# Choosing an expert's tokens: one sorted list per expert on 64 partitions, or four short sorted lists merged on 128

## The chip, the cores and the metric

The kernel runs on one core of a Trainium2 chip. The metric is the device time of one execution in microseconds (us), the median of several runs. The engines are called by the names that the profile uses: PE (TensorE, the matmuls), PEld (its weight loads), DVE (VectorE), ACT (ScalarE), POOL (GpSimd) and SP (SyncE, which issues the transfers here). They run their own instruction streams and meet only at semaphores.

## What is computed

The reference is a two-layer transformer on 8 sequences of 256 tokens with 128 features: a linear attention, a mixture of experts in which each expert chooses its tokens, a softmax attention with low-rank keys and values, and a second mixture of experts. The change is in the first mixture. Cut to what matters:

```python
gate_scores = softmax(x @ w_gate_w + w_gate_b)            # 8 experts
mask        = one_hot(top_k(gate_scores, 2)).sum(-2)
masked      = gate_scores * mask
route       = masked / (masked.sum(axis=0) + EPS) * capacity   # sum over sequences
_, seq_ids  = top_k(route by (expert, sequence), K)       # K = 256 // 2 = 128
h = gelu(x[seq_ids] @ W1[e] + b1[e])
o = h @ W2[e] + b2[e]                                     # added back at seq_ids
```

So for each of the 64 pairs of a sequence and an expert, the 128 tokens with the largest route value out of 256 are chosen. Many route values are exactly zero (a token that did not choose the expert); among equals, the token with the lower number goes first.

## The kernel before, in words

The program has four stages, each written once for every engine. A first loop (`chunks`) does the linear attention for 16 blocks of 128 tokens. Then a middle part does the gate and the choice of tokens and, beside it, other work that needs no choice. Then 64 steps (`a_steps`) of the second attention follow, two heads of one sequence each, on which the second layer's expert stage is built. The order on each engine is the order in which the code of that engine is written; nothing reorders it.

The middle part is what the change touches. It has these pieces.

- **Gate, on DVE.** L899 to L923 turn the gate's logits into `route`, 128 tokens on the partitions, for both halves of the 256 tokens. `s2_rt` counts the two writes of `route`.
- **Turn, on PE.** L1395 transposes the two halves into PSUM bank 2, pairs (64) on partitions and tokens (256) in a row; `s2_rT` tells DVE.
- **Choice, on DVE.** L927 copies the 64x256 values. Then 16 rounds: `max` (L930) finds the eight largest in each row, `match_replace` (L931) overwrites exactly those with -1. Each instruction waits for the one before. After 16 rounds the 128 chosen have the value -1, and L932 and L933 write the 0/1 masks `selb` (bf16) and `self32`; `s2_sb` and `s2_sel` tell the others.
- **Hidden layer, PE and ACT.** `hidden0(b)` (L1367) multiplies sequence b by the first expert weights into PSUM bank b % 2, and `gelu(b)` (L600) on ACT evaluates it. `hidden0(b)` waits until `gelu(b-2)` is done.
- **Folded attention weights, PE, ACT, POOL.** `multiplied(i)` (L1379), i from 0 to 7, makes one eighth of the products of the second attention's weights: four matmuls that contract over one head of 64 rows, even parts over rows 0 to 63 (`e` = 0) into bank 7, odd parts over rows 64 to 127 (`e` = 1) into bank 6. `made_high(i)` (L609, L610) on ACT copies the result twice out of PSUM (as `made32` and rounded, `A_hi` or `N_hi`), and `made_low(i)` (L414) on POOL subtracts one from the other (`A_lo`, `N_lo`). `made_high(i)` waits for `made_low(i-2)`, as `made32` has two buffers.
- **`keep_awake(bank, n)`** (L1283): n matmuls whose result nobody reads, which keep PE active while it has nothing else.
- **After the choice.** PE spreads the mask over the hidden units (`spread`, L1410), DVE multiplies it into the hidden layer (L940), PE multiplies by the second weights (`outputs0`, L1427) and adds the chosen experts' constants (`constants`, L1417, 16 matmuls in all), DVE adds to `X` and takes the moments (L946, L786 to L791), POOL takes the root (`root("s3", ...)`, L340), DVE normalises (L797), PE turns sequence 0 (`turn_s3`, L1206), ACT and DVE make its rounded and low parts (L628, L960). With these, and with all of `m_lo` (the eight `made_low`), the attention's first projection (L275 to L277) starts.

On POOL the order is: two `made_low`, a memset and a product that lay out the constants `b2b`, six `made_low`, a small memset of `u129`, the root, and then the attention's steps.

## Time and profile before

| | |
|---|---|
| time of the kernel, median of 3 runs | 526.43 us (526.22 to 529.66) |
| the profiled execution | 530.07 us, its span 528.4 us |
| PE busy | 509.3 us (96% of the span), 3322 matmul records |
| PEld busy | 440.0 us (83%) |
| DVE busy | 388.8 us (74%), 1050 instructions |
| ACT busy | 276.4 us (52%), 700 |
| POOL busy | 198.4 us (38%), 316 |
| chain that ended last | PE 84%, DVE 8%, POOL 4%, issue 2%, DMA 1%, ACT 1% |

The profile gives, for one execution, every instruction's start and length. An fp32 matmul of the program shows as two records on PE, so counts of records are twice those of the program's matmuls for fp32. A matmul's end is modelled and includes the way through the array, so matmuls follow each other more closely than their lengths say; the distance between starts is the measure. The granted clock is the share of full speed (2.4 GHz) that PE was given: 1.0, or 0.5 (1.2 GHz). In an answer's rows "x4" means four instructions of one kind merged; a bracket tells how long the engine was idle before and for whom.

### The profile page before, as it was taken

To read this page: it belongs to the slowest core of one execution; us is meant where nothing else is said; L and a number is where in the kernel's file an instruction comes from. 1 tells how busy PE (TensorE), PEld (TensorE's weight loads), DVE (VectorE), ACT (ScalarE), POOL (GpSimd) and SP (SyncE) were. 2 spreads that over 40 slices of the span, in tenths; PEclk is the share of its full clock that TensorE was granted. 3 is DMA by queue.
4 is the path that set the end of the run, shared out by engine and by line. 5 is a ranking of instruction groups with operands and counts; after the bars stand their busy time and mean duration, and the time that the engine had idled before them with its cause. 6 is when DMAs were issued, how large, how long until landed. Compare 5 with 4: busy or idle time off the path is not lost.

```text
span 528.4 us, 9915 instructions
## 1 busy us (share of the span) xinstructions
PE 509.3 (96%) x3322; PEld 440.0 (83%) x3322; DVE 388.8 (74%) x1050; ACT 276.4 (52%) x700; POOL 198.4 (38%) x316
## 2 busy tenths in 40 slices
PE   8899999999999999999999999999999998999895
PEld 6555558878899999999999999999999987889784
DVE  5899996674576875875875875875877876689784
ACT  3345544675566666666666666666666653212110
POOL 4768883451132232232232232232221211446454
PEclk9999998799999999999999999999999999999999
DMA  6500000000000000000000000000000000000000
GB/s 177 193 24 23 24 16 2 1 0 2 1 1 1 2 1 1 1 2 1 1 2 2 0 1 2 2 1 1 1 2 1 1 2 1 1 20 12 11 20 20
DMA packets 7200, 7.62 MB, mean 14 GB/s; under 512 B 1904, under 2 KB 6320, under 8 KB 7152
## 3 DMA queue, kind: packets, MB, share of 16 engines
q1 hardware_dynamic: 7152, 7.01, 4.4%
q8 instruction: 27, 0.44, 0.3%
q14 instruction: 21, 0.17, 0.1%
HBM read 5.96 MB, written 1.05 MB: 13 GB/s over the span
## 4 chain that ended last, share of the span: by engine, by line
PE 84%; DVE 8%; POOL 4%; issue 2%; DMA 1%; ACT 1%; SPq 0%; POOLq 0%; DVEq 0%; ACTq 0%
PE PS L1527 15%; PE PS L275 14%; PE PS L277 13%; PE PS L276 13%; PE PS L1483 5%; PE PS L1485 3%; PE PS L1247 2%; POOL early L351 2%; PE PS L1248 2%; PE PS L1367 2%; PE PS L1379 2%; PE PS L1496 2%; DVE mid L826 2%; PE PS L1277 1%; PE PS L1283 1%
## 5 line engine op out<-in xcount | busy, mean ns | idle before, releaser
L438 POOL TENSOR_SCALAR_AFFINE_SELECT pT<-pT 128x256 f32<-128x256 f32 x128 | 49.0, 407 | 196.8 <-ACT pT L655 196.8
L667 ACT CAST q_hi<-PS 1x128 fp32r<-1x128 f32 x256 | 65.8, 257 | 90.9 <-PE PS L1496 88.6
L1527 PE MATMUL PS<-U,pT 128*128 128x129 f32 x768 | 96.3, 275 | 0.3 <-DVE X L1003 0.3
L1527 PEld LDWEIGHTS PS<-U,pT 128*128 128x128 f32 x768 | 91.7, 193 | 0.4 <-issue 0.4
L1003 DVE SCALAR_TENSOR_TENSOR X<-PS,rden,X 128x128 f32<-128x128 f32 x256 | 78.0, 346 | 5.0 <-DVE rden L997 0.5
L975 DVE TENSOR_TENSOR q_lo<-PS,q_hi 128x512 fp32r<-128x512 f32 x64 | 44.2, 690 | 34.2 <-ACT q_hi L646 33.9
L986 DVE TENSOR_REDUCE negm<-PS 128x2 f32<-128x512 f32 x64 | 44.3, 693 | 32.7 <-PE PS L1485 32.4
L655 ACT ACTIVATE pT<-PS 128x768 f32<-128x768 f32 x64 | 51.9, 811 | 21.0 <-PE PS L277 20.7
L1483 PE MATMUL PS<-x_hi,q_hi 128*128 128x256 f32 (+1 forms) x256 | 47.8, 298 | 0.0
L275 PE MATMUL PS<-q_lo,x_hi 128*128 128x512 f32 (+1 forms) x128 | 44.0, 344 | 0.5 <-ACT q_hi L667 0.5
L277 PE MATMUL PS<-q_hi,x_hi 128*128 128x512 f32 (+1 forms) x128 | 43.2, 338 | 0.0
L276 PE MATMUL PS<-q_hi,x_lo 128*128 128x512 f32 (+1 forms) x128 | 43.0, 336 | 0.0
L1483 PEld LDWEIGHTS PS<-x_hi,q_hi 128*128 128x128 f32 x256 | 39.5, 193 | 1.7 <-issue 1.3
L646 ACT CAST q_hi<-PS 128x512 fp32r<-128x512 f32 x64 | 37.8, 591 | 3.1 <-PE PS L277 2.9
L678 ACT COPY U<-PS 128x512 f32<-128x512 f32 x64 | 37.6, 587 | 1.6
L351 POOL TENSOR_TENSOR early<-mid,early 128x1152 f32<-128x1152 f32 x16 | 35.1, 2193 | 6.0 <-DVE early L820 5.1
L340 POOL TENSOR_TENSOR rstd<-veps,neghalf 128x2 f32<-128x2 f32 (+2 forms) x19 | 14.9, 784 | 59.8 <-DVE veps L791 54.2
L1485 PE MATMUL PS<-maskneg,identb 128*128 128x256 bf16 x128 | 36.5, 285 | 0.0
L275 PE MATMUL PS<-x_lo,A_hi 128*128 128x256 f32 x128 | 36.2, 283 | 0.0
L276 PE MATMUL PS<-x_hi,A_lo 128*128 128x256 f32 x128 | 36.0, 282 | 0.0
L277 PE MATMUL PS<-x_hi,A_hi 128*128 128x256 f32 x128 | 36.0, 281 | 0.0
L486 POOL TENSOR_TENSOR mid<-early 128x512 f32<-128x512 f32 x15 | 19.7, 1313 | 30.7 <-DVE early L1144 30.7
(233 smaller groups left out, 1216.8 us busy)
## 6 DMA issues: line engine op xcount, KB each, us to landing
U<-in_wraw SPq DMA_DIRECT2D x4, 512.0 KB, 5.6
wstage<-in_wcut SPq DMA_DIRECT2D x16, 96.0 KB, 1.9
out<-X SPq DMA_DIRECT2D x7, 128.0 KB, 1.9
X<-in_x SPq DMA_DIRECT2D x1, 640.0 KB, 6.2
X<-in_x SPq DMA_DIRECT2D x1, 256.0 KB, 4.1
expand<-in_c_expand SPq DMA_DIRECT2D x1, 256.0 KB, 3.6
wqkv<-in_wqkv SPq DMA_DIRECT2D x1, 192.0 KB, 2.7
X<-in_x SPq DMA_DIRECT2D x1, 128.0 KB, 2.4
```

The costliest lines, as they stand in the source:

```text
L275: pe.matmul(dst, w[0], m[1], start=start, stop=False, skip_group_check=skip)
L276: pe.matmul(dst, w[1], m[0], start=False, stop=False, skip_group_check=skip)
L277: return pe.matmul(dst, w[0], m[0], start=False, stop=stop, skip_group_check=skip)
L351: pool.tensor_tensor(slot.rearrange("p (e h d) -> p e h d", e=LD + 1, h=LH), v9[:, c, :, :][:, :, :, None].broadcast_to([128, LD + 1, LH, ...
L438: last = pool.affine_select(out=blk, in_=blk, compare_op=ALU.is_ge, fill=0.0, base=0, pattern=[[0, 2], [1, 128]], channel_multiplier=-1)
L655: act.activation(pT[:, i % 2, :], PSf[:, 3 * 512:3 * 512 + 3 * S], ACT.Exp).then_inc(s["a_exp"], 1)
L667: last = act.copy(q_hi[0:1, k % RING, h, 128 * c:128 * c + 128], PS[row:row + 1, 1, 0:128])
L986: v.tensor_reduce(negm[:, k % 2, 1, :, 0], PS[:, 1, :].rearrange("p (h t) -> p h t", h=2), AX_X, ALU.max, negate=True)
L1003: last = v.scalar_tensor_tensor(out=Xb[:, b, c, :], in0=Y[:, h, c, 0:D], scalar=rden[:, k % 2, h, c, :], in1=Xb[:, b, c, :], op0=ALU.mult, ...
L1483: pe.matmul(PS[:, bank, keys * h:keys * h + keys], q_hi[:, r, h, 128 * c:128 * c + 128], x2_hi[:, b, 0:keys], start=(h == 0), stop=False, ...
L1485: last = pe.matmul(PS[:, bank, 0:2 * keys].rearrange("p (h t) -> p h t", h=2)[:, :, 128 * c:128 * c + 128], identb[:], maskneg[:, None, :] ...
L1527: last = pe.matmul(Y[:, h, c, :], pT[:, k % 2, o:o + 128], u129[:, p // 2 % RING, kt, 2 * (p % 2) + h, :], start=(kt == 0), stop=(kt == c))
```

## The change

The choice of tokens becomes another algorithm, and the work around it is put in another order.

On DVE, each row of 256 values is split into its two halves of 128 tokens, which lie on 128 partitions (the first half of all 64 pairs on partitions 0 to 63, the second on 64 to 127). Each half is again two lists of 64 values; by a table of signs one list is negated, so that one is sorted downwards and the other upwards. Each list is fully sorted by eight rounds of `max` and seven of `match_replace` on 64 values, the two lists by turns: each instruction waits only for the one of its own list. Seven steps of larger and smaller (two instructions of 64 values each) merge the two lists of a partition. Three instructions then find, across the two partition halves, the 128th largest value `least`. The masks are then: all values above `least`, and of those equal to it as many as are still missing, by a running count from the left.

```diff
             v.wait_ge(s["s2_rT"], 1)
-            link(v.tensor_copy(rank[0][:], PS[0:B * E, 2, 0:S]))
-
-            for r in range(K_TOP // 8):
-                link(v.max(top8[:], rank[r % 2][:]))
-                link(v.match_replace(rank[(r + 1) % 2][:], top8[:], rank[r % 2][:], -1.0))
-            v.tensor_scalar(selb[:], rank[(K_TOP // 8) % 2][:], 0.0, None, ALU.is_lt).then_inc(s["s2_sb"], 1)
-            v.tensor_scalar(self32[0:B * E], rank[(K_TOP // 8) % 2][:], 0.0, None, ALU.is_lt).then_inc(s["s2_sel"], 1)
+            N = B * E
+            vals = PS[0:N, 3, 0:S]
+            v.wait_ge(s["s2_sg"], 4)
+            link(v.tensor_tensor(half[0][:], PS[:, 2, 0:128], signs[:], ALU.mult))
+            lists = ((slice(0, 64), "s2_x"), (slice(64, 128), "s2_y"))
+            for r in range(8):
+                for cols, name in lists:
+                    if r >= 1:
+                        v.wait_ge(s[name], 2 * r)
+                    top = order[0][:, cols.start + 8 * r:cols.start + 8 * r + 8]
+                    v.max(top, half[r % 2][:, cols]).then_inc(s[name], 1)
+                if r < 7:
+                    for cols, name in lists:
+                        v.wait_ge(s[name], 2 * r + 1)
+                        top = order[0][:, cols.start + 8 * r:cols.start + 8 * r + 8]
+                        v.match_replace(half[(r + 1) % 2][:, cols], top, half[r % 2][:, cols], -1e30).then_inc(s[name], 1)
...
+            for i in range(6):
+                src, dst = (t[:].rearrange("p (g n h) -> p g n h", n=2, h=32 >> i) for t in (order[(i + 1) % 2], order[i % 2]))
+                v.wait_ge(s["s2_m"], 2 * i + 2)
+                for n, op in enumerate((ALU.max, ALU.min)):
+                    v.tensor_tensor(dst[:, :, n, :], src[:, :, 0, :], src[:, :, 1, :], op).then_inc(s["s2_m"], 1)
+            v.wait_ge(s["s2_m"], 14)
+            link(v.tensor_scalar(other[:], order[1][N:], -1.0, None, ALU.mult))
+            link(v.tensor_tensor(other[:], other[:], order[1][0:N], ALU.max))
+            link(v.tensor_reduce(least[:], other[:], AX_X, ALU.min))
+            v.wait_ge(s["s2_rT"], 2)
+            v.tensor_scalar(equal[:], vals, least[:], None, ALU.is_equal)
+            link(v.tensor_scalar(above[:], vals, least[:], 0.0, ALU.is_gt, ALU.add, accum_out=count[:]))
+            link(v.tensor_tensor_scan(upto_[:], equal[:], equal[:], count[:], ALU.add, ALU.max))
+            link(v.scalar_tensor_tensor(out=equal[:], in0=upto_[:], scalar=float(K_TOP), in1=equal[:], op0=ALU.is_le, op1=ALU.mult))
+            v.tensor_tensor(selb[:], above[:], equal[:], ALU.add).then_inc(s["s2_sb"], 1)
+            v.tensor_tensor(self32[0:N], above[:], equal[:], ALU.add).then_inc(s["s2_sel"], 1)
```

On POOL, four small memsets write the table of signs ahead of the first `made_low`, and the last four `made_low` wait for the choice:

```diff
-            for i in range(2, 8):
+            for i in range(2, 4):
+                made_low(i)
+            pool.wait_ge(s["s2_sel"], 1)
+            for i in range(4, 8):
                 made_low(i)
```

On ACT, `gelu` and `made_high` go in pairs. On PE, `multiplied(j)` now does an even and an odd part together, one matmul of each by turns; one transpose of all of `route` (128x128) goes ahead of the two of before, and all three ahead of `hidden0(1)`; the ten keep-awake matmuls behind them are gone, and the twelve before the spread become six:

```diff
-                for t in range(4):
-                    w, m = (kvT[h, 1, p0 + t, :], wo_raw[h, p0 + t, :]) if of_n else (wq_raw[h, p0 + t, :], kvT[h, 0, p0 + t, :])
-                    last = pe.matmul(PS[:, 7 - e, 128 * t:128 * t + 128], w, m, start=True, stop=True)
-                last.then_inc(s["m_p"], 1)
+                for t in range(4):
+                    for e in range(2):
+                        h = slice(HD * e, HD * e + HD)
+                        w, m = (kvT[h, 1, p0 + t, :], wo_raw[h, p0 + t, :]) if of_n else (wq_raw[h, p0 + t, :], kvT[h, 0, p0 + t, :])
+                        last = pe.matmul(PS[:, 7 - e, 128 * t:128 * t + 128], w, m, start=True, stop=True)
+                        if t == 3:
+                            last.then_inc(s["m_p"], 1)
...
-            pe.wait_ge(s["m_hi"], 8)
-            spread(1, 7)
+            spread(1, 4)
...
+            pe.wait_ge(s["m_hi"], 8)
             constants(B - 1, 6, 0).then_inc(s["s3_c"], 1)
+            pe.wait_ge(s["s3_hm"], 2)
+            turn_s3(0, 4)
             keep_awake(3, 4)
-            turn_s3(0, 4)
-            keep_awake(3, 6)
```

**PE, from the first weight products to the first spread.** Here `kvT` and `U` are the operands of `multiplied`, `x1T` and `w1a` those of `hidden0`, `ones` the keep-awake matmuls. Before:

```order
L1379 MATMUL PS<-kvT,U 128x128 x8
L1367 MATMUL PS<-x1T,w1a 128x256 x4
L1395 MATMUL PS<-ident,route 64x128 x2
L1283 MATMUL PS<-ones 128x128 x10
L1367 MATMUL PS<-x1T,w1a 128x256 x2
L1379 MATMUL PS<-kvT,U 128x128 x4
L1367 MATMUL PS<-x1T,w1a 128x256 x2
L1379 MATMUL PS<-kvT,U 128x128 x4
```

The same place in the changed program, up to the spread:

```order
L1433 MATMUL PS<-kvT,U 128x128 x8
L1420 MATMUL PS<-x1T,w1a 128x256 x2
L1447 MATMUL PS<-ident,route 128x128
L1450 MATMUL PS<-ident,route 64x128 x2
L1420 MATMUL PS<-x1T,w1a 128x256 x6
L1433 MATMUL PS<-kvT,U 128x128 x8
L1420 MATMUL PS<-x1T,w1a 128x256 x4
L1433 MATMUL PS<-U,kvT 128x128 x8
L1420 MATMUL PS<-x1T,w1a 128x256 x4
L1433 MATMUL PS<-U,kvT 128x128 x8
L1336 MATMUL PS<-ones 128x128 x6
L1466 MATMUL PS<-selb,expand 128x256 x2
```

The transposes of `route` stand one `hidden0` (two matmuls) earlier, and the parts of the weights come in eights instead of fours.

**POOL, from the first low part to the root.** `A_lo` and `N_lo` are the results of `made_low`. Before:

```order
L414 TENSOR_TENSOR A_lo<-made,A_hi 128x4x128 [waits m_32,m_hi,s2_rt,ld_w1]
L414 TENSOR_TENSOR A_lo<-made,A_hi 128x4x128 [waits m_hi,m_32]
L420 MEMSET mid 128x1024
L422 TENSOR_TENSOR mid<-b2a,rows 64x1024 [waits s3_b2]
L414 TENSOR_TENSOR A_lo<-made,A_hi 128x4x128 [waits m_hi,m_32] x2
L414 TENSOR_TENSOR N_lo<-made,N_hi 128x4x128 [waits m_hi,m_32] x4
L427 MEMSET U 128x32 [waits m_p]
L340 TENSOR_TENSOR rstd<-veps,neghalf 128x2 [waits s3_va]
```

Now:

```order
L428 TENSOR_TENSOR A_lo<-made,A_hi 128x4x128 [waits m_32,s2_rt,m_hi,ld_w1,s2_sg]
L428 TENSOR_TENSOR A_lo<-made,A_hi 128x4x128 [waits m_hi,m_32]
L434 MEMSET mid 128x1024
L436 TENSOR_TENSOR mid<-b2a,rows 64x1024 [waits s3_b2]
L428 TENSOR_TENSOR A_lo<-made,A_hi 128x4x128 [waits m_hi,m_32] x2
L428 TENSOR_TENSOR N_lo<-made,N_hi 128x4x128 [waits m_hi,m_32,s2_sel]
L428 TENSOR_TENSOR N_lo<-made,N_hi 128x4x128 [waits m_hi,m_32] x3
L444 MEMSET U 128x32 [waits m_p]
L347 TENSOR_TENSOR rstd<-veps,neghalf 128x2 [waits s3_va]
```

All four `N_lo` now stand behind `s2_sel`, which is the end of the choice, and the root still stands behind all of them.

## Rows read from the trace of the kernel before

**Rows 1.** The chain that ended last, in order of time: start us, us, what.

```profile
92.47 3.02 PE PS L1379 x16
95.49 3.69 PE PS L1367 x8
...
101.63 0.87 PE PS L1367 x4
102.50 1.09 PE PS L1379 x8
103.58 1.06 PE PS L1367 x4
...
114.31 2.87 PE PS L1283 x24
...
119.56 3.13 PE PS L1417 x28
```

**Rows 2.** Timeline of DVE around the choice: start us, us, instruction.

```profile
95.81 0.36 DVE L923 SCALAR_TENSOR_TENSOR route<-gate,dsum 128x64 f32<-128x64 f32 x2
99.43 0.42 DVE L927 COPY rank<-PS 64x256 f32<-64x256 f32 x1 [3.27 <-PE PS L1395]
99.88 0.42 DVE L930 MAX8 top<-rank 64x8 f32<-64x256 f32 x1
...
100.42 0.40 DVE L931 MATCH_REPLACE8 rank<-top,rank 64x256 f32<-64x256 f32 x1
...
115.58 0.28 DVE L933 TENSOR_SCALAR self<-rank 64x256 f32<-64x256 f32 x1
...
121.91 0.60 DVE L797 TENSOR_SCALAR xn<-X,mv,rstd 128x127 f32<-128x127 f32 x2 [0.82 <-POOL rstd L340]
124.24 0.42 DVE L960 TENSOR_TENSOR x_lo<-PS,x_hi 128x256 fp32r<-128x256 f32 x1 [1.73 <-ACT x_hi L628]
```

**Rows 3.** Timeline of PE: two stretches of weight products, and the end of the part.

```profile
92.39 1.22 PE L1379 MATMUL PS<-kvT,U 64*128 64x128 f32 x4
...
93.42 1.65 PE L1379 MATMUL PS<-kvT,U 64*128 64x128 f32 x9
...
123.41 0.38 PE L1206 MATMUL PS<-ident,xn 128*128 128x128 f32 x2
...
124.89 0.36 PE L275 MATMUL PS<-x_lo,A_hi 128*128 128x256 f32 x1
```

**Rows 4.** PE's stage by stage: stretch, busy by engine, granted clock, DMA share.

```profile
98.00:99.00 1.00, 1.00 (x4) 0.57 (x4) 0.00 (x0) 0.75 (x2) 1.00 (x2) 0.50 0.00 0
99.00:100.00 1.00, 1.00 (x10) 1.00 (x9) 0.53 (x2) 0.79 (x2) 0.92 (x2) 0.99 0.00 0
```

**Rows 5.** Timeline of DVE: an instruction that waited, and one behind it that did not.

```profile
127.54 0.69 DVE L986 TENSOR_REDUCE negm<-PS 128x2 f32<-128x512 f32 x1 [0.29 <-PE PS L1485]
128.15 0.41 DVE L987 TENSOR_REDUCE negm<-PS 128x2 f32<-128x256 f32 x1
```

**Rows 6.** Timeline of ACT: the first gelu, a rounded copy, the last copy of tokens.

```profile
97.91 0.84 ACT L600 ACTIVATE early<-PS,b1a 128x256 f32<-128x256 f32 x2
...
104.10 0.59 ACT L610 CAST A_hi<-PS 128x512 fp32r<-128x512 f32 x1
...
123.83 0.37 ACT L628 CAST x_hi<-PS 128x256 fp32r<-128x256 f32 x1 [0.70 <-PE PS L1206]
```

**Rows 7.** Timeline of POOL: low parts and the root.

```profile
96.30 2.49 POOL L414 TENSOR_TENSOR A_lo<-made,A_hi 128x512 fp32r<-128x512 f32 x2 [8.87 <-DVE route L923]
...
104.83 1.27 POOL L414 TENSOR_TENSOR A_lo<-made,A_hi 128x512 fp32r<-128x512 f32 x1 [3.19 <-ACT A_hi L610]
...
121.17 0.70 POOL L340 TENSOR_TENSOR rstd<-veps,neghalf 128x2 f32<-128x2 f32 x1 [4.09 <-DVE veps L791]
```

**Rows 8.** Timelines of DVE, then of POOL, at one moment of the second expert stage.

```profile
468.06 1.31 DVE L1087 TENSOR_TENSOR gate<-gate,bg 128x32 f32<-128x32 f32 x1
...
468.03 1.28 POOL L486 TENSOR_TENSOR mid<-early 128x512 f32<-128x512 f32 x1 [0.35 <-DVE early L1144]
```

More of the change, by code:

```diff
@@ L124, in build @@
         route = sb("route", [128, C, B, E])
-        rank = [sb(f"rank{i}", [B * E, S]) for i in range(2)]
-        top8 = sb("top8", [B * E, 8])
+        signs = sb("signs", [128, 128])
+        half = [sb(f"half{i}", [128, 128]) for i in range(2)]
+        order = [sb(f"order{i}", [128, 128]) for i in range(2)]
+        other = sb("other", [B * E, 128])
+        least = sb("least", [B * E, 1])
+        above = sb("above", [B * E, S])
+        count = sb("count", [B * E, 1])
+        equal = sb("equal", [B * E, S])
+        upto_ = sb("upto", [B * E, S])
         selb = sb("selb", [B * E, S], BF16)
@@ L170, in build @@
             s1_den s1_num s1_o s1_oT s1_oTs s1_pr s1_res s1_stat s1_mv s1_rs2 s1_sh s1_x1T s1_x1s s1_lg s1_vec
[L171 removed]
+            s2_vec s2_d s2_e s2_rt s2_rT s2_sb s2_sel s2_x s2_y s2_m s2_sg
             s3_b2 s3_c s3_cs s3_cx s3_h s3_g s3_m s3_ms s3_hm s3_o s3_xn s3_xT s3_xs s3_hi s3_lo s3_vec
@@ L408, in _ @@
             chunks(pool, ((2, key_values), (7, root1), (2, cut_low), (2, last_root), (2, fold_out)))
+            for n in range(2):
+                pool.memset(signs[:, 64 * n:64 * n + 64], 1.0 - 2 * n).then_inc(s["s2_sg"], 1)
+            pool.wait_ge(s["s2_sg"], 2)
+            for n in range(2):
+                pool.memset(signs[64:128, 64 * n:64 * n + 64], 2.0 * n - 1).then_inc(s["s2_sg"], 1)
+            pool.wait_ge(s["s2_sg"], 4)
             def made_low(i):
@@ L620, in _ @@
             gelu(1)
-            for i in range(2, 8):
-                gelu(i)
-                made_high(i)
+            for j in range(1, 4):
+                for i in (2 * j, 2 * j + 1):
+                    gelu(i)
+                for i in (2 * j, 2 * j + 1):
+                    made_high(i)
             act.activation(warm[:], ones[0:1, 0:1], ACT.Exp)
@@ new lines, in _ @@
+            for _, name in lists:
+                v.wait_ge(s[name], 15)
+            for n, op in enumerate((ALU.max, ALU.min)):
+                v.scalar_tensor_tensor(out=order[1][:, 64 * n:64 * n + 64], in0=order[0][:, 64:128], scalar=-1.0, in1=order[0][:, 0:64],
+                                       op0=ALU.mult, op1=op).then_inc(s["s2_m"], 1)
+            for i in range(6):
+                src, dst = (t[:].rearrange("p (g n h) -> p g n h", n=2, h=32 >> i) for t in (order[(i + 1) % 2], order[i % 2]))
+                v.wait_ge(s["s2_m"], 2 * i + 2)
+                for n, op in enumerate((ALU.max, ALU.min)):
+                    v.tensor_tensor(dst[:, :, n, :], src[:, :, 0, :], src[:, :, 1, :], op).then_inc(s["s2_m"], 1)
@@ L1388, in _ @@
             multiplied(0)
-            multiplied(1)
             hidden0(0)
-            hidden0(1)
-            for c in range(C):
-                pe.wait_ge(s["s2_rt"], c + 1)
-                last = pe.transpose(PS[0:B * E, 2, 128 * c:128 * c + 128], route[:, c, :, :].rearrange("p b e -> p (b e)"), ident[:])
-            last.then_inc(s["s2_rT"], 1)
-            keep_awake(4, 10)
-            for i in range(2, 8):
-                hidden0(i)
-                multiplied(i)
-            keep_awake(5, 12)
+            pe.wait_ge(s["s2_rt"], C)
+            pe.transpose(PS[:, 2, 0:128], route[:, :, :, :].rearrange("p c b e -> p (c b e)"), ident[:]).then_inc(s["s2_rT"], 1)
+            pe.wait_ge(s["m_kvs"], 4)
+            for c in range(C):
+                last = pe.transpose(PS[0:B * E, 3, 128 * c:128 * c + 128], route[:, c, :, :].rearrange("p b e -> p (b e)"), ident[:])
+            last.then_inc(s["s2_rT"], 1)
+            hidden0(1)
+            for j in range(1, 4):
+                hidden0(2 * j)
+                hidden0(2 * j + 1)
+                multiplied(j)
+            keep_awake(5, 6)
             pe.wait_ge(s["w_split"], NT)
```

16 lines of the change are left out of this document (6 added, 10 removed).

## The prediction, made before the changed kernel ran

> **What bounds the kernel now.** I read the chain that ended last first: 84% of it is PE, and from 92.5 us to the attention it is almost only PE. So what ends the middle part is PE's queue, not the choice of tokens. The chain shows why [rows 1]: PE's last weight product ends at 114.31, then twelve keep-awake matmuls run until 114.31 + 2.87 = 117.18, and the spread starts only there. The choice itself ended at 115.58 + 0.28 = 115.86 [rows 2], 1.3 us earlier. From 117.18 on the chain is PE again until the constants end at 119.56 + 3.13 = 122.69; sequence 0 is turned at 123.41 and the attention's first projection starts at 124.89 [rows 3]. From there 64 attention steps run on a full PE, and nothing in them is changed, so I forecast the start of that projection and move all that follows by the same amount. That amount is taken from the profiled execution (530.07 us, span 528.4) and subtracted from the median, 526.43.
>
> The timeline of DVE then shows the choice: copy at 99.43, 16 rounds, each 0.42 for the eight largest, 0.40 for the replacing, and waits and a load of the eight values between; (115.58 - 99.88) / 16 is 0.98 a round, less the first mask's share [rows 2]. And it shows 3.27 us of waiting ahead of it: `route` was ready at 95.81 + 0.36 = 96.17, but PE did both `hidden0` first. PE did them slowly, four records in 1.85 us against 1.06 later [rows 1]: its granted clock was 0.50 until 99.0 and 1.0 after [rows 4].
>
> **Weight products by turns.** Early parts (e = 0) and late ones (e = 1) use different rows of the array. In the first row one part ran alone: 4 records started in the 1.0 us from 92.39. In the next 0.8 us both were under way and 9 started, the second row [rows 3]. So two row halves do run at once. Before, this happened only where two parts met. By turns it should hold throughout: 16 records in the time of 8, 1.09 us at full clock [rows 1] and about 2.0 at half. `multiplied(0)` then ends near 94.4 instead of 95.4, `hidden0(0)` near 96.3, and the transposes follow at once, `route` having just come. Before, DVE began 0.25 after `hidden0` had ended (95.49 + 3.69 = 99.18, then 99.43) [rows 1, 2]. With 0.2 more for a turn at half clock I take **DVE's start at 96.75**, 2.7 us earlier.
>
> **The new choice on DVE.** Durations: 512 values take 0.69, 256 take 0.41 [rows 5], so 64 take 0.22 and 128 take 0.28. Two forms of cost: a following instruction that waits for the result starts 0.03 to 0.04 after the end (99.85 to 99.88 [rows 2]); one that doesn't starts before the end (0.61 after a start of 0.69) [rows 5], 0.08 early, so 0.14 apart for 64 values. A `match_replace` costs its load too: 100.42 - 100.30 = 0.12 with the wait, 0.08 without [rows 2]. A round of four instructions by turns is then: first max 0, first load 0.28, first replace 0.36, second load 0.48, second replace 0.56, next round 0.68. With some cost for the many waits I take 0.72. Sum:
> - product with the signs 0.33, seven rounds of 0.72 and a last of 0.40: **5.8**, to 102.5;
> - seven merging steps of two instructions, 0.14 + 0.22 + 0.04 = 0.40: **2.8**;
> - the tail: negate 0.25, max 0.32, min 0.32, equal 0.34, above with its sum 0.55, running count between 0.46 and 0.73 (no such row; one or two cycles a value; I take 0.7), missing 0.46, `selb` 0.42: **3.4**; `self32` 0.34 later.
>
> Alone that is 12.0 us to `selb` (108.75) where before it was 16.2.
>
> The Trainium skill's page "VectorE: DVE Perf Modes", section "The DRAIN you can't avoid", speaks against turns: by it the next instruction starts only when the pipe is empty, and dropping waits gains nothing. By rows 5 it starts 0.08 early, as that page's own section on two instructions with no wait between them allows; by the DRAIN rule alone the round would be the one of the second rival below.
>
> **A collision.** DVE instructions that read two SBUF tensors can be held by POOL. One that handles 32 values took 1.31 us, ending just as the POOL instruction beside it did, 469.31 [rows 8]; its own cost is under 0.2. `max` and `match_replace` are not held: they kept their pace while POOL made low parts at 104.83 [rows 2, 7]. The merging steps read two SBUF tensors; so the question is what POOL does at 102.5. It does `made_low(2)` and `(3)`. Their time comes from ACT: `gelu(0)` ends at 98.75 as before [rows 6], `hidden0(2)` and `(3)` take to 100.9, `multiplied(1)` to 102.0, and the two high parts end at 103.1 and 104.2 (1.10 each, from the product's end at 102.50 + 1.09 to 104.10 + 0.59; low starts 0.14 after [rows 1, 6, 7]). So POOL works from 103.2 to 105.7 (2.5 for two, [rows 7]). DVE has done two steps by then; the other five (2.0) follow from 105.7: **107.8**, then the tail: `selb` **111.2**, `s2_sel` **111.55**. The collision costs 2.5 us.
>
> The Trainium skill's "SBUF — State Buffer", section "SBUF: two separate sides", says the pair of ports is an exclusive lock for the whole instruction; rows 8 agree, and by it at most one DVE instruction slips in between POOL's two.
>
> **What ends the part then.** PE: rounds are now paced by ACT (four gelu halves 1.7, two high parts 2.1, and hand-overs: 3.85 for two parts against 4.29 on PE). The last weight product ends near 109.1, six keep-awake take 1.4: 110.6. So PE waits for `selb` until 111.3 and reaches the turn at 111.3 + 5.5 = 116.8. POOL is later: behind `s2_sel` stand four `made_low`, 4 x 1.25, before the root. The path is 111.55 + 5.05 (lows) + 0.15 (the small memset, estimated) + 0.75 (root, with its wait) + 0.65 (normalise [rows 2]) = **118.2** for the turn. Before, the root was waited for only by itself: 4.09 us of idle POOL stood ahead of it [rows 7]. From the turn to the projection: ACT 0.42 after, DVE 0.41 after that, 0.42 and a hand-over [rows 2, 3, 6]: 1.3. **Projection at 119.5** instead of 124.89: 5.4 us. Also the high parts 6 and 7, which wait for low parts 4 and 5, end at 115.3, before PE's last constants need bank 6 at 116.4: nothing. The signs' memsets lie in POOL's idle 8.87 us before 96.30 [rows 7]: nothing. The removed keep-awake matmuls filled PE's wait for ACT: nothing but the clock (below). Forecast: 526.43 - 5.4 = **521.0**.
>
> **Rivals.**
> 1. *No collision* (19%): POOL's two low parts miss the merge, if the lists end later or the high parts come at another time. `selb` 108.8, `s2_sel` 109.1, turn by POOL 115.7; by PE, whose keep-awake now ends later than the choice, 110.6 + 5.5 = 116.1; projection 117.5: 7.4 us, **519.0**. For: only some tenths separate list end and POOL's start. Against: POOL's 2.5 us are a quarter of the choice, and the tail reads SBUF pairs too.
> 2. *Turns gain nothing* (15%): each instruction runs to its end, 0.22 + 0.22 + 2 x 0.32 = 1.08 a round, lists end at 105.0; the merge meets only the rest of POOL's work and ends at 108.9 with 0.45 a step; `s2_sel` 112.7, projection 120.7: 4.2 us, **522.2**.
> 3. *The row halves don't overlap in this order* (5%): `multiplied` takes 2.2, DVE starts 1.0 later, PE ends its products near 113 and the spread is at 114.4, projection 121.5: **523.1**. Against: rows 3.
> 4. *The clock falls once more* (9%): PE now waits for ACT in each round and for POOL at the end, and its ten plus six keep-awake matmuls are gone. Before, PE was slow up to 99.0 [rows 1, 4]. Such a stretch over the path behind the choice doubles PE's part of 5.5, of which POOL's lateness hides 1.4; with the first steps 4.5 us: **525.5**.
> 5. *The other side, slower* (5%): a fixed cost for each instruction that 64 values don't shrink. The choice has 69 instructions (with loads) where it had 51. If each costs 0.08 us over my price, the choice ends 5.4 us later and nothing is gained; at 0.15 it is **531**. Against: 32 values in under 0.2 and a load in 0.08. It decides from 0.08.
>
> **Numbers.** The likeliest, with the collision, has 47%, its own range 519.9 to 522.2. The range of 80% goes from the no-collision case to the third rival: 518.6 to 523.3; it leaves out the fourth and the fifth and a little below. About 1%, 5.3 us, is what a measurement can tell from no change: under 521.2 lie the first rival and two thirds of the likeliest, 0.51; over 531.7 next to nothing but the fifth, 0.03; within, 0.46.
>
> **What would show it.** In the changed profile: two merging instructions of 1.2 us or one long hold at 103 to 106 (collision); a pitch of 0.7 or of 1.1 for the rounds; nine or so records a microsecond in `multiplied` at half clock, twice that later; the first sign product at 96.7; the turn released by DVE's normalise and this by POOL's root, with no POOL idle ahead of the root; granted clock 1.0 after 99. The forecast is wrong if the attention's steps themselves change length, or if the fall of the clock is elsewhere.

## The result, and the profile after

| | before | after |
|---|---|---|
| median | 526.75 us (9 runs, 526.22 to 529.66) | 524.05 us (9 runs, 522.74 to 524.85) |
| ratio, 95% interval | 1 | 0.9936 (0.9921 to 0.995) |
| the profiled execution | 530.07 us, span 528.4 | 523.84 us, span 522.1 |
| first projection of the attention starts | 124.89 [rows 3] | 119.23 |

The change makes the kernel 0.64% faster: 2.7 us, or 3.7 against the median of all the runs of the kernel before made in this study (527.76, 88 runs). The forecast was 521.0 with a range up to 523.3; the time lies above it. Nearly every step in the profile came at the forecast time (one of them for another reason, below), the projection's start within 0.3 us. What was wrong is how this start was turned into a time.

The page of the changed kernel, its head and the chain that ended last:

```profile
span 522.1 us, 9852 instructions
PE 499.1 (96%) x3279; PEld 430.7 (82%) x3279; DVE 387.1 (74%) x1068; ACT 275.7 (53%) x700; POOL 199.2 (38%) x320
PE 77%; DVE 9%; POOL 4%; issue 3%; SPq 2%; ACT 2%; DMA 1%; POOLq 0%; DVEq 0%; ACTq 0%
```

PE is off the chain for a longer time (84% before). The timeline of DVE in the changed kernel (start us, us, instruction, in brackets the idle time before and its releaser):

```profile
96.31 0.36 DVE L942 SCALAR_TENSOR_TENSOR route<-gate,dsum 128x64 f32<-128x64 f32 x2
97.10 0.29 DVE L953 TENSOR_TENSOR half<-PS,signs 128x128 f32<-128x128 f32 x1 [0.43 <-PE PS L1447]
97.42 0.35 DVE L960 MAX8 order<-half 128x8 f32<-128x64 f32 x2
97.70 0.08 DVE L965 MATCH_VALUE_LOAD half<-order,half 128x8 f32 x1
97.77 0.21 DVE L965 MATCH_REPLACE8 half<-order,half 128x64 f32<-128x64 f32 x1
97.89 0.08 DVE L965 MATCH_VALUE_LOAD half<-order,half 128x8 f32 x1
...
98.08 0.35 DVE L960 MAX8 order<-half 128x8 f32<-128x64 f32 x2
...
102.83 4.49 DVE L975 TENSOR_TENSOR order<-order 128x64 f32<-128x64 f32 x12
...
109.15 0.74 DVE L983 TENSOR_TENSOR_SCAN upto<-equal,count 64x256 f32<-64x256 f32 x1
...
110.38 0.42 DVE L985 TENSOR_TENSOR selb<-above,equal 64x256 bf16<-64x256 f32 x1
110.72 0.41 DVE L986 TENSOR_TENSOR self<-above,equal 64x256 f32<-64x256 f32 x1
...
117.06 0.60 DVE L816 TENSOR_SCALAR xn<-X,mv,rstd 128x127 f32<-128x127 f32 x2 [1.98 <-POOL rstd L347]
```

Against [rows 2]: the wait of 3.27 us ahead of the choice is 0.43, a round takes 0.66 (97.42 to 98.08) and not 0.98, and DVE now waits for POOL's root 1.98 us ahead of `xn`. The twelve merging instructions take 4.49. POOL in the changed kernel shows what held them, and what comes last:

```profile
103.16 2.50 POOL L428 TENSOR_TENSOR A_lo<-made,A_hi 128x512 fp32r<-128x512 f32 x2 [0.90 <-ACT A_hi L627]
111.21 5.08 POOL L428 TENSOR_TENSOR N_lo<-made,N_hi 128x512 fp32r<-128x512 f32 x4 [5.56 <-DVE self L986]
...
116.30 0.72 POOL L347 TENSOR_TENSOR rstd<-veps,neghalf 128x2 f32<-128x2 f32 x1
```

Before, 4.09 us of idle POOL stood ahead of the root [rows 7]; now there is none. The timeline of PE in the changed kernel:

```profile
94.46 1.13 PE L1420 MATMUL PS<-x1T,w1a 128*128 128x256 f32 x4
96.73 0.33 PE L1447 MATMUL PS<-ident,route 128*128 128x128 f32 x1 [1.13 <-DVE route L942]
...
107.55 1.16 PE L1433 MATMUL PS<-U,kvT 64*128 64x128 f32 x16 [0.32 <-ACT N_hi L627]
...
110.94 0.38 PE L1466 MATMUL PS<-selb,expand 64*128 64x256 bf16 x2 [0.70 <-DVE selb L985]
...
113.21 3.29 PE L1473 MATMUL PS<-mid,self 128*128 128x128 f32 x28
117.81 0.41 PE L1259 MATMUL PS<-ident,xn 128*128 128x128 f32 x2 [1.31 <-DVE xn L816]
...
119.23 0.36 PE L282 MATMUL PS<-x_lo,A_hi 128*128 128x256 f32 x1
```

PE had ended `hidden0(0)` at 94.46 + 1.13 = 95.59 and waited 1.13 us for `route`, which DVE finished at 96.31 + 0.36 = 96.67. So the start of the choice at 97.10 hangs on DVE's own gate here, and no longer on PE.

The granted clock is the difference that the forecast passed over. The windows of the changed kernel (stretch, busy time of the engines, then the granted clock, DMA share and GB/s):

```profile
88.00:93.00 5.00, 5.00 (x25) 4.78 (x25) 2.48 (x9) 1.17 (x3) 0.00 (x0) 0.50 0.01 2
...
94.00:95.00 1.00, 1.00 (x13) 0.83 (x11) 0.93 (x5) 0.43 (x1) 0.00 (x0) 1.00 0.00 0
```

Here PE ran at 1.2 GHz (0.50) for 6.8 us, from 87.1 to 93.9. In the profiled execution of before the same kind of stretch was 10.2 us long, from 88.8 to 99.0; its end is [rows 4], its bulk this row of the windows of before:

```profile
89.00:98.00 9.00, 9.00 (x38) 8.10 (x38) 5.80 (x22) 4.86 (x9) 1.70 (x2) 0.50 0.00 1
```

### The profile page after: what moved, and what is told of

It is laid out like the page before. It is cut to its first block, busy times and chain, and to the rows that moved or that the text cites. A ratio compares the mean times of both kernels' runs of the same rounds, so it can differ in the third digit from the quotient of the medians.

```text
span 522.1 us, 9852 instructions
## 1 busy us (share of the span) xinstructions
PE 499.1 (96%) x3279; PEld 430.7 (82%) x3279; DVE 387.1 (74%) x1068; ACT 275.7 (53%) x700; POOL 199.2 (38%) x320
## 4 chain that ended last, share of the span: by engine, by line
PE 77%; DVE 9%; POOL 4%; issue 3%; SPq 2%; ACT 2%; DMA 1%; POOLq 0%; DVEq 0%; ACTq 0%
PE PS L1583 16%; PE PS L282 13%; PE PS L284 13%; PE PS L283 13%; PE PS L1539 5%; PE PS L1541 3%; PE PS L1301 2%; PE PS L1552 2%; DVE mid L845 2%; PE PS L1330 1%; PE PS L1300 1%; POOL early L358 1%; DMA wstage<-in_wcut 1%; PE PS L1483 1%; SPq L302 1%
## 5 line engine op out<-in xcount | busy, mean ns | idle before, releaser
L686 ACT CAST q_hi<-PS 1x128 fp32r<-1x128 f32 x256 | 66.2, 259 | 90.7 <-PE PS L1552 88.3
L1583 PE MATMUL PS<-U,pT 128*128 128x129 f32 x768 | 96.3, 275 | 0.2 <-DVE X L1056 0.2
```

Source lines behind the costliest of these rows:

```text
L686: last = act.copy(q_hi[0:1, k % RING, h, 128 * c:128 * c + 128], PS[row:row + 1, 1, 0:128])
L1583: last = pe.matmul(Y[:, h, c, :], pT[:, k % 2, o:o + 128], u129[:, p // 2 % RING, kt, 2 * (p % 2) + h, :], start=(kt == 0), stop=(kt == c))
```

## The experiments

Two theories stood at the start. **The base**: the 5.4 us of the forecast mix the change with an execution of before in which PE happened to run at the low clock for longer; at an equal stretch the change gains less. **The part**: a new wait (the collision on DVE, POOL's low parts ahead of the root) gives back part of the gain, and the 5.4 us were there to be had. Both can hold in part, so each piece was undone or removed alone. Times are medians; each ratio is against the kernel before on the same chip.

### The kernel before, once more

No edit.

> The kernel before, unchanged, with a new profile. Theory A (the clock): the execution profiled at first (530.07 us) was 3.3 us above the median 526.75 because PE's slow stretch, 88.8 to 99.0 us, fell wholly on a piece that PE bounds. Then an execution near 526.5 has a slow stretch that ends earlier (3 us of clock at half speed less for every 1.6 us), its first projection of the attention starts near 121.5 instead of 124.9, and the 403.5 us behind that start are unchanged. Theory B (the attention): the start is at 124.9 again and the 3 us lie behind it. Theory C (the start of the kernel: loads): the 3 us lie before 85 us.

527.92 us (12 runs), ratio 1.0001 (0.9984 to 1.0018). Its profiled execution took 528.07 us, 2.0 less than that of the prediction, with no edit at all. A row of the windows, then the timeline of PE:

```profile
88.00:93.00 5.00, 5.00 (x25) 5.00 (x26) 2.06 (x8) 1.16 (x3) 0.00 (x0) 0.50 0.01 2
```

```profile
115.43 0.39 PE L1410 MATMUL PS<-selb,expand 64*128 64x256 bf16 x2
...
123.21 0.36 PE L275 MATMUL PS<-x_lo,A_hi 128*128 128x256 f32 x1
```

The low clock lasted 6.8 us instead of 10.2, the spread started at 115.43 instead of 117.12 and the projection at 123.21 instead of 124.89. In before all of this is one queue of PE, so the longer stretch went straight into the time. The 12 runs went from 526.3 to 529.97, those with a mean granted clock of 0.990 near 529.8 and those with 0.995 to 0.997 near 526.9. (The mean is of the whole execution, so it is only a rough sign of the stretch's length.) The three times shown with the kernel before, 526.43 among them, had two from the lower end.

### The changed kernel, once more

No edit.

> The changed kernel once more, for a second profile and on the chip of the other runs of this call. If the length of TensorE's low-clock stretch from about 88 us (6.8 us in its first profile) is no property of the program, it may be 3.4, 6.8 or 10.2 us here; by the rows of the serial variant (10.2 us, projection at 119.7) and of root_wait (3.4 us, 118.6) the projection would start between 118.9 and 119.6, and the median is 523.5 to 524.5.

523.72 us (4 runs), ratio 0.9902 (0.9868 to 0.9936). The stretch was again 6.8 us long, the projection started at 119.06. With the nine runs above the median is 523.89 (522.74 to 524.85): a spread of 2.1 us, where the kernel before has 4.4 (526.12 to 530.53 on this chip). A stretch of 3.4 or 10.2 us did not come up in this second profile; it did in variants of the kernel, below. The time of the changed kernel moves with the clock too, but less: three of the thirteen runs have a mean of 0.995 or 0.996 and took 522.74 to 522.98, the ten with 0.992 or 0.993 took 523.49 to 524.85.

### The weight products in sequence, not by turns

```diff
-                for t in range(4):
-                    for e in range(2):
+                for e in range(2):
+                    for t in range(4):
```

> The changed kernel with the even part of each weight product wholly ahead of the odd one instead of one matmul of each by turns. If the overlap of the row halves comes from the turns, each of the three later pairs takes 2.2 us instead of 1.16; PE's last product ends 3 us later, at 111.8, six keep-awake take it to 113.3, and the projection starts at 120.2, 1 us later. If the array overlaps the two halves anyway, as it did for half of the records where two parts met in the kernel before, a pair takes 1.7 and PE ends at 110.3: no measurable change.

524.23 us (7 runs), ratio 0.9939 (0.9919 to 0.9959). Timeline of PE:

```profile
101.21 1.71 PE L1433 MATMUL PS<-kvT,U 64*128 64x128 f32 x16
...
111.51 0.39 PE L1466 MATMUL PS<-selb,expand 64*128 64x256 bf16 x2
...
119.72 0.36 PE L282 MATMUL PS<-x_lo,A_hi 128*128 128x256 f32 x1
```

Turns make 16 records take 1.16 us where the sequence takes 1.71: the two row halves do run at once. (The sequence is not at 2 x 1.09 = 2.2 either; the halves still meet in the middle.) But the time is 0.2 to 0.3 us from that of the changed kernel, within the spread. The end of the products is not what ends the part. And this execution had the long stretch of 10.2 us (88.3 to 98.5), as before had; the projection starts 0.5 us later than in the changed kernel, where in before 3.4 us more of low clock cost 1.7. So the new order seems to take a good part of the clock's effect out of the time. One execution of a variant can't settle it: its stretch also began 1.2 us later, and `route` was ready 0.56 us earlier than in the changed kernel (96.11 against 96.67), though PE, still at the low clock, turned it only at 97.22.

### The choice alone, and the order alone

The new choice with the order of before on PE, ACT and POOL (new_choice_old_order):

```diff
-            for i in range(2, 4):
-                made_low(i)
-            pool.wait_ge(s["s2_sel"], 1)
-            for i in range(4, 8):
+            for i in range(2, 8):
...
-            for j in range(1, 4):
-                hidden0(2 * j)
-                hidden0(2 * j + 1)
-                multiplied(j)
-            keep_awake(5, 6)
+            for i in range(2, 8):
+                hidden0(i)
+                multiplied(i)
+            keep_awake(5, 12)
```

> The kernel before with only the choice exchanged (and the transposes that it needs); PE, ACT and POOL keep their old order. My theory: PE's queue bounds (weight products to 112.5, twelve keep-awake matmuls to 115.4 in the second look at the kernel before), so a mask that is ready by 112 gains nothing: within 0.5 us of the kernel before. The merging steps meet low parts every 2.15 us and take longer than in the changed kernel. Rival: the choice was on the path: 3 us faster.

The old choice in the new order (old_choice):

```diff
-            link(v.tensor_tensor(half[0][:], PS[:, 2, 0:128], signs[:], ALU.mult))
...
+            link(v.tensor_copy(rank[0][:], PS[0:B * E, 3, 0:S]))
+            for r in range(K_TOP // 8):
+                link(v.max(top8[:], rank[r % 2][:]))
+                link(v.match_replace(rank[(r + 1) % 2][:], top8[:], rank[r % 2][:], -1.0))
```

> The changed kernel's order of work (paired weight products, early transposes, four low parts behind the choice) with the old choice of 16 rounds on 64 partitions. The choice then starts at 97.5 and takes 16.2 us: mask near 113.7, against 110.8 in the changed kernel. My theory, in which POOL's four low parts and the root behind the mask end the part: projection 8.1 us after the mask's second copy, near 122.0, 2.8 us later than the changed kernel's 119.23: about 526.8. Rival: PE's own queue bounds and the choice does not matter: within 1 us of the changed kernel.

Neither gains: 527.72 us, ratio 1.0004 (0.9983 to 1.0025), and 526.85 us, ratio 0.9991 (0.9974 to 1.0008), 10 runs each. PE with the choice alone, then PE with the order alone:

```profile
111.99 2.94 PE L1331 MATMUL PS<-ones 128*128 128x128 f32 x24
114.87 0.39 PE L1460 MATMUL PS<-selb,expand 64*128 64x256 bf16 x2
...
122.64 0.36 PE L282 MATMUL PS<-x_lo,A_hi 128*128 128x256 f32 x1
```

```profile
113.13 0.58 PE L1434 MATMUL PS<-selb,expand 64*128 64x256 bf16 x2 [3.01 <-DVE selb L953]
...
117.19 4.39 PE L1441 MATMUL PS<-mid,self 128*128 128x128 f32 x28
...
122.91 0.35 PE L284 MATMUL PS<-x_lo,A_hi 128*128 128x256 f32 x1 [0.22 <-DVE x_lo L981]
```

With the choice alone PE's queue ends the part as before; the choice is over by 113.1 and waits for it. With the order alone PE waits 3.01 us for the choice; and toward the end of that idle time its clock falls again, for 6.8 us from 112.7 (the 28 constants take 4.39 instead of 3.29). So the gain belongs to the pair, as the prediction's first part has it: PE's queue bounds before, and the choice once that is shortened.

For the order alone this is not the whole reason. In the changed kernel the projection starts 8.10 us after the second mask is ready (111.13 to 119.23). At that distance it would have started at 121.3 here, where the mask was ready at 113.19; it started at 122.91. By this estimate 1.6 us of what the order alone fails to gain is the second fall of the clock, and no run shows the order alone without it.

### The collision on DVE

The low parts 2 and 3 on POOL are cut to 4 of 128 columns (the rest is set to zero by two memsets ahead of the first low part, not shown, so this part of the weights is inexact); what merges meanwhile on DVE is unchanged (thin_low):

```diff
+                if i in (2, 3):
+                    pool.tensor_tensor(lo[:, :, 0:4], made32[:, i % 2, :, 0:4], hi[:, :, 0:4].bitcast(F32), ALU.subtract).then_inc(s["m_lo"], 1)
+                    return
```

> The changed kernel with the low parts 2 and 3 cut to 4 of 128 columns of each block (the rest is zero, so part of the attention's weights lacks its low bits). If POOL's instructions hold the merging steps, the twelve of them, 4.49 us in the changed kernel, take 12 x 0.2 = 2.4 us, and the mask is ready 2.1 us earlier, near 108.7. PE's keep-awake matmuls then end at 110.2 and bound the spread, so the attention starts only 1.5 to 2 us earlier. If the merging steps are slow by their strided access, they stay at 4.5.

521.85 us (1 run). Timelines of DVE, POOL and PE:

```profile
102.61 2.36 DVE L981 TENSOR_TENSOR order<-order 128x64 f32<-128x64 f32 x12
...
108.03 0.42 DVE L991 TENSOR_TENSOR selb<-above,equal 64x256 bf16<-64x256 f32 x1
```

```profile
102.28 0.22 POOL L432 TENSOR_TENSOR A_lo<-made,A_hi 128x16 fp32r<-128x16 f32 x1 [0.29 <-ACT A_hi L633]
```

```profile
117.05 0.35 PE L282 MATMUL PS<-x_lo,A_hi 128*128 128x256 f32 x1
```

Without POOL's 2.5 us the twelve instructions take 2.36 instead of 4.49, and `selb` and the projection come 2.35 and 2.18 us earlier. (The low clock near 88 us lasted 3.4 us here, but the merge began only 0.2 us earlier than in the changed kernel, so nearly all of this is the merge.) The collision is real and costs 2.1 us (one execution, but each of the twelve instructions is in it); the prediction had it at 2.5. This is its first rival, with the projection at 117.05 for the 117.5 worked out there. Its time for it was 519.0, and the run took 521.85: 2.85 us more, though the projection came earlier than forecast. That is the same gap as in the forecast itself and cannot come from the choice.

The Trainium skill ("SBUF — State Buffer", section "SBUF: two separate sides") says that the pair of ports is locked for the whole instruction; 4.49 against 2.36 agrees.

### POOL's last four low parts

They no longer wait for the choice (no_defer):

```diff
-            pool.wait_ge(s["s2_sel"], 1)
```

> The changed kernel without the wait for the choice ahead of made_low(4). The low parts 4 and 5 then run near 106.4 to 109 and hold DVE in the merge and the tail: up to 2.5 us later for the mask, near 113. In return POOL's queue is empty when the choice ends and the root is not late. Theory POOL-bound: mask +2.0, POOL path -3.5, so PE's path bounds, spread at 113 + 6.9 = 119.9 for the projection against 119.23: 0.7 us slower or equal. If holding costs nothing, 1.3 us faster.

527.47 us (10 runs), ratio 0.9994 (0.9977 to 1.0011). Timelines of DVE, then PE:

```profile
103.18 6.48 DVE L974 TENSOR_TENSOR order<-order 128x64 f32<-128x64 f32 x12
...
113.67 0.42 DVE L984 TENSOR_TENSOR selb<-above,equal 64x256 bf16<-64x256 f32 x1
```

```profile
114.23 0.38 PE L1465 MATMUL PS<-selb,expand 64*128 64x256 bf16 x2 [3.48 <-DVE selb L984]
...
115.73 2.07 PE L1482 MATMUL PS<-w2a,mid 128*128 128x128 f32 x8
117.59 3.74 PE L1472 MATMUL PS<-mid,self 128*128 128x128 f32 x28
```

I expected a loss of 0.7 us and got over 3. DVE is held for longer (`selb` 3.3 us later, 0.35 of it already at the merge's start), and what I had left out is the second fall of the clock: after 3.48 us of idle PE it was low for 3.4 us from 115.1, over the path to the end (the eight L1482 records take 2.07 instead of 1.16). The line that defers the low parts is worth the whole gain of the change.

### The root ahead of the last low part

```diff
-            for i in range(4, 8):
+            for i in range(4, 7):
                 made_low(i)
             pool.wait_ge(s["m_p"], 8)
             pool.memset(u129[:, :, :, :, D:D + 1], 1.0).then_inc(s["ones"], 1)
             root("s3", 1, slice(C, 2 * C))
+            made_low(7)
```

> The changed kernel with POOL's root of sequence 0 and the small memset moved ahead of the last low part (made_low(7)). If POOL's queue is what ends the middle part (turn at 117.8 released by the normalising at 117.06, PE idle 1.31 us ahead of it), the root comes 1.25 us earlier, the turn is bound by PE's constants at about 116.6, and the kernel is 1.1 us faster: 522.9 against 524.05. If the low part itself is what the attention waits for, nothing changes.

523.7 us (5 runs), ratio 0.992 (0.9901 to 0.9938): no gain beyond the spread. The root came 0.5 us earlier, in an execution in which `route` and with it the masks came 0.6 and 0.5 us later; against the mask the root is 1.0 us earlier, about as expected. But then low part 7 held the normalising, which reads SBUF alone, and ACT was late:

```profile
116.53 1.53 DVE L816 TENSOR_SCALAR xn<-X,mv,rstd 128x127 f32<-128x127 f32 x2 [0.83 <-POOL rstd L347]
```

0.60 had become 1.53. So low part 7 was made to wait for `xn` (root_wait):

```diff
             root("s3", 1, slice(C, 2 * C))
+            pool.wait_ge(s["s3_xn"], 1)
             made_low(7)
```

> As root_early, but POOL's last low part also waits until DVE has normalised sequence 0, so that it can't hold that (in root_early it took 1.53 us instead of 0.60). If POOL's queue and that hold are all that bound here, the normalising ends at 116.5, the turn is bound by PE's constants near 116.5, the last low part ends at 117.8 and the projection starts at 118.0 to 118.2 against 119.23: 1.1 us faster than the changed kernel at an equal slow stretch of the clock. If the projection waits for the low part's end rather than the turn, only 0.5.

523.21 us (6 runs), ratio 0.992 (0.99 to 0.9941). PE waited 1.23 us ahead of the spread, and the clock fell again (3.4 us from 111.7, the constants took 4.29). The projection at 118.64 is 0.6 us earlier than in the changed kernel, but the masks were ready 0.8 us earlier, as `route` was; so this profile shows no gain behind the mask. With ten keep-awake matmuls for six (root_wait_awake):

```diff
-            keep_awake(5, 6)
+            keep_awake(5, 10)
```

> The kernel root_wait with ten instead of six ones-matmuls by which TensorE stays busy before the spread of the weights. In root_wait TensorE stood idle 1.23 us before the spread (110.13) and its granted clock was low again for 3.41 us from 111.69, over the 28 records at L1474 (4.29 us against 3.29 in the changed kernel). Theory: four more records (0.22 us each at full clock in the rows of before) close most of that idle, the second stretch of low clock goes, and the 28 records take 3.3 us; but the turn of xn waits for VectorE's xn in either case (115.59 + 0.61), so the projection starts as in root_wait and the median stays at 523.2 within 0.3. Rival: the low clock also held the turn and the projection; then the median is 522.6 to 522.9.

523.11 us (6 runs), ratio 0.9892 (0.9866 to 0.9918). The second fall went (the constants took 3.29), and the time did not move, as the first theory there had it. Of these two variants the twelve runs have a median of 523.2, the thirteen of the changed kernel 523.9; the spreads overlap, and on one chip the last pair was 523.11 against 523.72. So it is the best version found, by half a microsecond that is not settled. ACT says why it isn't more. Timelines of ACT and PE in root_wait_awake:

```profile
115.09 1.28 ACT L644 ACT_TABLE_LOAD   x1
...
116.49 1.51 ACT L651 COPY x1T<-PS 128x512 f32<-128x512 f32 x3
117.91 0.36 ACT L653 COPY x1T<-PS 128x256 f32<-128x256 f32 x1
118.17 0.36 ACT L648 CAST x_hi<-PS 128x256 fp32r<-128x256 f32 x1
```

```profile
116.95 0.41 PE L1260 MATMUL PS<-ident,xn 128*128 128x128 f32 x2 [0.22 <-DVE xn L817]
...
119.14 0.36 PE L282 MATMUL PS<-x_lo,A_hi 128*128 128x256 f32 x1 [0.88 <-DVE x_lo L1014]
```

The turn is 0.86 us earlier than in the changed kernel (117.81), but `x_hi` stands in ACT's queue behind a table load and four copies, without a gap, and these behind the high parts 6 and 7, which wait for POOL's low parts. In the changed kernel ACT had waited only 0.17 us for the turn ahead of `x_hi`: two chains of nearly the same length come from `s2_sel`, and cutting one gains next to nothing.

### Where the low clock comes from

In each profile so far the stretch starts between 86.7 and 89.3 us, in or behind a run of small matmuls (128 x 8) without a gap; in the changed kernel they are 20 records from 85.41. One 128 x 128 matmul of ones was added behind the four small ones of each of seven sequences, to before and to after:

```diff
                     last.then_inc(s["s1_lg"], 1)
+                    if b < 7:
+                        pe.matmul(PS[:, 4, 0:128], ones[:], ones[:], start=True, stop=True)
```

> The kernel before with one added 128 x 128 ones-matmul behind the four small ones (128 x 8) of each of the first seven sequences in L1299's group; the output is the same. Ahead of the low-clock stretch TensorE does many of these small matmuls. Theory A: the stretch comes from what TensorE does between 78 and 88 us; then it is gone or shorter, a piece bound by TensorE is 1.7 to 5 us shorter less 1.5 us for the seven added, and the median is 524 to 527. Theory B: the stretch does not depend on it: it stays, 3.4 to 10.2 us long, and the median is 527.8 to 529.3 (the seven added cost up to 1.5 us).

> The changed kernel with the same seven added matmuls. Theory A (the stretch comes from TensorE's work ahead of it): the stretch is gone; since the changed kernel's end of the choice hangs on VectorE and GpSimd, it gains less than before_fill: 523.5 to 524.5. Theory B: the stretch stays; 524 to 525.5. In either case, if the kernel before gains from a shorter stretch and this one does not, the difference of the two is smaller than 2.7 us.

528.05 us (10 runs), ratio 0.9995 (0.9974 to 1.0017), and 524.62 us (5 runs), ratio 0.9921 (0.9893 to 0.9949). A window and PE of before_fill, then a window of after_fill:

```profile
84.00:89.00 5.00, 5.00 (x48) 5.00 (x46) 2.55 (x11) 2.70 (x7) 1.79 (x5) 1.00 0.00 0
```

```profile
97.38 0.43 PE L1397 MATMUL PS<-ident,route 128*64 128x128 f32 x2 [1.38 <-DVE route L923]
...
123.30 0.36 PE L275 MATMUL PS<-x_lo,A_hi 128*128 128x256 f32 x1
```

```profile
98.00:102.00 4.00, 4.00 (x12) 2.96 (x10) 3.97 (x38) 1.68 (x4) 3.92 (x4) 0.57 0.01 4
```

In before_fill the stretch is gone altogether: all ten runs have a mean clock of 0.998 to 1.000, and they lie within 1.3 us (527.54 to 528.79), where the kernel before on the same chip spread over 4.4. So the stretch depends on what PE does ahead of it, and it is the source of most of the spread. Whether it is the work of the added matmuls that counts, or only that they move what follows in time, was not separated.

The median did not improve, for two reasons. The seven added cost PE time, and the time won was not all to be had: PE reached the transposes early and waited 1.38 us for `route`, which was ready at 97.45 (97.32 in before_again). DVE's gate now bounded. The kernel before shows what looks like the same floor without any edit. Of the 79 runs of it with a clock on record, those with a mean of 0.990 have a median of 529.5 us, 0.992 to 0.994 of 527.8, 0.995 of 526.3, 0.997 of 526.9 and 0.999 (two runs) of 526.7: from 0.995 on more clock buys nothing more. So 3.4 us of low clock seem to cost 1.7 us only while PE's queue is what bounds.

In after_fill the first stretch went too, but PE then waited 2.93 us for `route`, and its clock was low for 3.4 us from 98.5. Whether fewer added matmuls would keep the clock at less cost was not tried.

## Why the prediction was wrong

**What was right.** That PE's queue bounded before and the choice would afterwards; and these, forecast then measured, in us:

| step | forecast | changed kernel |
|---|---|---|
| DVE starts on the choice (for another reason, below) | 96.75 | 97.10 |
| a round | 0.72 | 0.66 |
| lists end | 102.5 | 102.3 |
| POOL's low parts 2 and 3 | 103.2 to 105.7 | 103.16 to 105.66 |
| merge ends | 107.8 | 107.32 |
| tail to `selb` | 3.4 | 3.45 |
| `selb`, `s2_sel` ready | 111.2, 111.55 | 110.80, 111.13 |
| last weight product ends | 109.1 | 108.7 |
| turn of `xn` | 118.2, behind POOL's root | 117.81, behind POOL's root |
| projection | 119.5 | 119.23 |

The merge's own 2.8 us was 2.8 without POOL (thin_low, all fourteen instructions), the collision 2.1 for 2.5. The second rival (turns gain nothing) fell with the round of 0.66; the Trainium skill's section "Two Vector instructions with no wait between them" on "VectorE: DVE Perf Modes", not the DRAIN rule alone, fits the rows: the replacement of one list runs to 97.77 + 0.21 = 97.98, and the load of the other starts at 97.89. The third fell with 1.16 for 16 records. The fourth (a second fall of the clock) did not happen here, with 0.70 us of idle PE ahead of the spread; it did in three variants with 1.23 to 3.48. The length of the idle time does not decide by itself: ahead of `route` 2.23 us in thin_low brought none, 2.93 in after_fill did.

**What came out right by luck.** DVE's start was forecast from PE: low clock until 99.0 as before, `hidden0(0)` to 96.3, `route` ready at 96.17. In the run PE was at full clock from 93.9 and through at 95.59, but `route` came at 96.67, and DVE's start followed it. The two errors nearly cancel (96.75 and 97.10). `route` itself differs between executions: in the twelve profiles without the seven added matmuls it was ready anywhere from 95.95 to 97.32. The gate waits for PE's small matmuls of 8 columns, and a run of 20 of their records took 2.30 us in the prediction's execution of before, where the clock fell behind them, and 2.88 in before_again, where it fell among them.

**The step that failed** is this sentence: "That amount is taken from the profiled execution (530.07 us, span 528.4) and subtracted from the median, 526.43." Over 14 profiled executions of 12 kernels, the time less the projection's start is one constant within 0.7 us:

| execution | stretch of low clock near 88, us | projection | time | difference |
|---|---|---|---|---|
| before (the prediction's) | 10.2 | 124.89 | 530.07 | 405.2 |
| before_again | 6.8 | 123.21 | 528.07 | 404.9 |
| new_choice_old_order | 3.4 | 122.64 | 527.76 | 405.1 |
| before_fill | none | 123.30 | 528.09 | 404.8 |
| changed kernel | 6.8 | 119.23 | 523.84 | 404.6 |
| after_again | 6.8 | 119.06 | 523.89 | 404.8 |
| serial | 10.2 | 119.72 | 524.35 | 404.6 |
| root_wait | 3.4 | 118.64 | 523.25 | 404.6 |
| thin_low | 3.4 | 117.05 | 521.85 | 404.8 |

(The other five lie between 404.5 and 404.9.) The forecast's own start with the constant of the very execution that it was read from gives 119.5 + 405.2 = 524.7, and with the usual one 524.3; 524.05 was measured. Subtracting from the median instead counted the long stretch as a gain of the change: 124.89 - 123.21 = 1.7 us of it are the clock. And 526.43, the median of three, was itself 1.3 below the median of 88. Together 3.0, the whole miss (524.05 - 521.0); what else differs (a start 0.3 us early, remainders up to 0.7 apart) is smaller and cancels in part. The two errors have one source: an execution with the low clock for longer stood on one side of a subtraction, and a median with shorter stretches on the other.

The rows for it were at hand: the clock was 0.50 until 99.0 [rows 4], and the prediction itself says that PE did `hidden0` slowly. It names the two times, 530.07 and 526.43, and does not ask what in the trace could be the 3.6 us between them. All five rivals rest on the same base, so the range was some 3 us too low as a whole.

**What the change is really worth.** At an equal stretch of 6.8 us: 123.21 - 119.23 = 4.0 at the projection, 528.07 - 523.84 = 4.2 in time; but `route` was ready 0.65 us later in the first of the two, so some of this may be the execution's and not the change's. With the added matmuls in both, and the first stretch gone: 528.05 - 524.62 = 3.4. Over all medians 527.76 - 523.89 = 3.9. A single comparison says less: 2.7 us in the nine runs of each, 5.1 on the chip of after_again (528.86 - 523.72), where nine of the 18 runs of before took 529 us or more and one of the first nine. Of the theories the first is right. One wait that the forecast lacked is there, the 1.13 us for `route`, and with it DVE started 0.35 us later than forecast; the projection came 0.3 earlier all the same. The collision and POOL's low parts had been counted.

## What to carry to other kernels

Where a change moves the start of an unchanged remainder, forecast the start and add the remainder as read from the same execution; do not subtract a shift of one execution from a median of others. Look for a stretch of low granted clock on a PE-bound piece before using a single execution: its length differs between executions of one kernel, and a change that takes this piece off the critical path gains less than it seems where the profiled one had the longest. Where a step comes at its forecast time, look at what released it too: here DVE's start did, and PE was not what it waited for. When a wait is removed, look at all chains that come from the same event: here ACT was through with its copies only 0.17 us before it had the turned tokens behind POOL's root.

## What was not expected of the hardware

- The stretch of low clock began in the changed kernel while PE had work without a gap (20 small records from 85.41 to 87.99), and was 3.4, 6.8 or 10.2 us long in different executions. With seven matmuls of 128 columns added among those of 8 columns it did not come in ten of ten runs.
- The normalising by a per-partition scale (`xn`, one SBUF tensor of 127 columns as input) was held by POOL too: 1.53 us for two instead of 0.60. The prediction had spoken only of instructions that read two SBUF tensors.
- A running count over 256 values takes 0.74 us, where other instructions of 256 values take 0.42; that is the upper of the prediction's two bounds. Reading out the sum of `above` is an instruction of its own, 0.07 us.
